# Output weights, attention output, q and k as f16 halves in place of f32r in a recurrent block with a routed attention layer

## Chip, cores and metric

The kernel runs on all eight cores of one Trainium2 chip. Every core has two of the 16 sequences and all of the weights; the cores don't talk to each other. The metric is the device time in microseconds of the slowest core. TensorE's clock has the levels 1.2 and 2.4 GHz; a granted clock of 1.00 in a view is the upper one, 0.50 the lower.

## What is computed

The input is 16 sequences of 1024 tokens with 256 channels. A recurrent block comes first, then a layer norm; an attention layer follows whose projections are chosen by a router with 8 experts, and a second layer norm. Cut to what matters (`m` is the mask of the chosen experts for each token, 0 or 1):

```python
u = x @ Wi.T + bi;  g = sigmoid(x @ Wg.T + bg)
h[t] = g[t] * h[t-1] + (1 - g[t]) * u[t]
x = layernorm(x + h @ Wo.T + bo)

m, routing_weights = router(x)                     # 8 experts
q = einsum('tc,ecd,te->td', x, q_proj, m)          # k and v alike, d = 128
scores = causal(q @ k.T / sqrt(128));  attn = softmax(scores)
attn_out = attn @ v
final = einsum('td,edc,te->tc', attn_out, o_proj, m * routing_weights)
out = layernorm(x + final)
```

## The kernel before

**Split products.** A product that has to be nearly as exact as f32 is computed from two halves of each operand: `high` is the value rounded to a shorter type, `low` what is left of it. `split()` in the TensorE part lists three passes, high by high, low by high and high by low, and `passes()` issues them as three matmuls into the same PSUM bank (line 536, the line under which nearly all of TensorE's work stands in the views). The halves are f16 for the masked input `xm` with the weights `wqkv`, for the router, and for the softmax weights `pt` with `v`; they are f32r (4 bytes an element) for the recurrent block (`xh`, `xl`, `wr`), for the scores (`qk`), and for the output projection (`a` and `wo_e`). For the f16 halves of weights a factor UP = 2**8 is multiplied in and DOWN = 2**-8 taken out later, to keep the low halves in f16's range.

**Tiling.** A core's 2048 tokens are taken in four units of 512 (`u`), the first of them in two chunks, so there are five chunks `c`. Tokens are also counted in tiles of 128, 8 in each sequence (`b`, `j`). The steps that matter here:
- `qkv c e o`: six f16 matmuls (2 halves of the channels, 3 passes), expert `e`, output `o` (q, k, v); they add up over the 8 experts in PSUM banks 0 to 2. 120 such steps.
- `qkv_out u o`: ScalarE writes the high half of q or k (line 796), VectorE the low one (line 1113).
- `score b j`: the scores of tile j against the keys of tiles 0 to j, three passes with up to 512 columns, and one bf16 matmul for the causal mask (line 657). VectorE takes the maximum (line 1125), ScalarE the `exp` (line 813), `p_turn` transposes 128 x 128 blocks on TensorE (line 664), and ScalarE and VectorE split them into `pt` (lines 826, 1135).
- `pv u`, and `pv_tile j` for the last four tiles: the weighted sum over `v`. ScalarE writes its high half into `a` (lines 834, 840), VectorE the low one (lines 1140, 1145).
- `o_proj b j part`: three f32r matmuls of 512 columns, two experts at once. Even parts are scaled and added to the tile in `x1` by VectorE (line 1170), odd ones scaled by ScalarE (line 858, waited for as `side_scaled`) and added by GpSimd (line 1270). `weigh u` makes the factors `cw` from the routing weights and the softmax sums (line 1158).
- `tile_end` and `fin`: the second layer norm (lines 1178 to 1189), and the output's DMA.
- `w_high 3 part`, `w_low 3 part`: the halves of the output weights, on ScalarE (line 728) and VectorE (line 910); their f32 source lies in the buffer of `pt`.

**Order.** One list, `STEPS`, gives the order of all steps; every engine walks through it and issues its own share, so each engine's order is fixed. Semaphores are counted ahead from the same list (`count_banks`). Between `qkv` steps stand the score and output steps of earlier units; in the last line, after the last `qkv`, only the rest of the second sequence is left: its last scores, the four `pv_tile`, the output parts of tiles 4 to 7 and their layer norms.

Of the kernel before, what the change touches and what calls it, by code (L numbers as in the profile page):

```python
# [22 lines left out]
BATCHES, T, C = 16, 1024, 256  # L23
B = BATCHES // CORES
E, D = 8, 128
P = 128
NT = T // P
HT = T // 2
UT = HT // P
# [5 lines left out]
UP = 2.0 ** 8  # L35
DOWN = 2.0 ** -8
QK_SCALE = (DOWN * float(D) ** -0.5, DOWN)
OFF = 1e9
CAUSAL = -3.0e38
X1T_RING, MK_RING, TMP_RING = 3, 4, 3  # L40
# [271 lines left out]
def rglru_moe(nc, x, xt, wig, small, bo, gates, sim, q_proj, k_proj, v_proj, o_proj, out):  # L312
    f32, f32r, f16, bf16 = mybir.dt.float32, mybir.dt.float32r, mybir.dt.float16, mybir.dt.bfloat16
    ALU, ACT, AX = mybir.AluOpType, mybir.ActivationFunctionType, mybir.AxisListType

    with ExitStack() as ctx:  # L316
        def sb(name, shape, dt):
            return ctx.enter_context(nc.sbuf_tensor(name, shape, dt))
# [3 lines left out]
        def sem(name):  # L322
            if name not in sems:
                sems[name] = ctx.enter_context(nc.semaphore(name))
            return sems[name]
# [5 lines left out]
        earlier = sb("earlier", [P, E, E], f32)  # L331
        wr = sb("wr", [P, 2, 3, KC, C], f32r)
        wqkv = sb("wqkv", [P, 2, 3, E, KC, D], f16)
        wo_e = sb("wo_e", [P, 2, E * C], f32r)
        sn = sb("sn", [P, KC, 2 * E], f16)
        sim_sb = sb("sim_sb", [P, KC, E], f32)
        sim_sq = sb("sim_sq", [P, KC, E], f32)
# [27 lines left out]
        gw = sb("gw", [P, B * NT, E], f32)  # L365
# [3 lines left out]
        mk = sb("mk", [P, MK_RING, 2, HT], f16)  # L369
        xm32 = sb("xm32", [P, E * KC * HT], f32)  # L370
        xm = xm32[:, :].bitcast(f16).rearrange("p (r s t) -> p r s t", r=E, s=2 * KC)
        qk = sb("qk", [P, 2, 2, T], f32r)
        vt = sb("vt", [P, HT], f32)
        v = sb("v", [P, 2, NT, D], f16)

# [4 lines left out]
        psums = sb("psums", [P, B * NT], f32)  # L380
        pinv = sb("pinv", [P, B * NT], f32)
        cw = sb("cw", [P, NT, E], f32)
        a = sb("a", [P, 2, HT], f32r)
        tmp = sb("tmp", [P, TMP_RING, C], f32)
        side = sb("side", [P, 2, C], f32)
        vp2 = sb("vp2", [P, B * NT], f32)
# [15 lines left out]
        v_raw, o_raw = (pt32[:, n * 2048:(n + 1) * 2048] for n in range(2))  # L402
# [4 lines left out]
        banks = [psum[n // 2][:, n % 2 * HT:(n % 2 + 1) * HT] for n in range(8)]  # L407

        def wait(eng, name, value):
            if value > 0:  # L410
                eng.wait_ge(sem(name), value)
# [6 lines left out]
        def bank_full(eng, *step):  # L418

            eng.wait_ge(sem(FULL[step][0]), FULL[step][1])  # L420

        def bank_read(eng, *step):

            eng.wait_ge(sem(FREED[step][0]), FREED[step][1])

        def bank_of(*step):
            use = bank_use(step)[0]
            return psum[use[0] // 2] if len(use) == 2 else banks[use[0]]
# [4 lines left out]
        def free_signal(*step):  # L433
            return sem(FREED[step][0])

        def unit(u):

            b, h = divmod(u, 2)
            return b, h, slice(h * HT, (h + 1) * HT), slice(h * UT, (h + 1) * UT)

        def tiles(u):
            return slice(u * UT, (u + 1) * UT)
# [266 lines left out]
        def _(act):  # L709
# [14 lines left out]
            def w_high(n, part):  # L724
                half = slice(part * 1024, (part + 1) * 1024)
                if n == 3:
                    act.wait_ge(sem("o_loaded"), 16)
                    act.activation(wo_e[:, 0, half], o_raw[:, half], ACT.Copy).then_inc(sem("o_high"), 1)
                    return
                act.wait_ge(sem(f"qkv_loaded{n}"), 16)  # L730
                act.activation(wqkv[:, 0, n, :, :, :].rearrange("p e k d -> p (e k d)")[:, half], raw[n][:, half],
                               ACT.Copy, scale=UP).then_inc(sem("qkv_high"), 1)
# [54 lines left out]
            def qkv_out(u, o):  # L787
# [5 lines left out]
                if b:  # L793

                    bank_full(act, "score", b - 1, NT - 1)
                act.activation(qk[:, 0, o, tok], banks[o], ACT.Copy, scale=QK_SCALE[o]).then_inc(sem("qk_high"), 1)

# [31 lines left out]
            def pv(u):  # L829
                if u:  # L830

                    bank_full(act, "o_proj", (u - 1) // 2, ((u - 1) % 2 + 1) * UT - 1, 3)
                bank_full(act, "pv", u)
                act.activation(a[:, 0, :], bank_of("pv", u), ACT.Copy).then_inc(sem("ah_ready"), 1)

            def pv_tile(j):
                q = slice((j % UT) * P, (j % UT + 1) * P)
                bank_full(act, "o_proj", B - 1, j - UT, 3)
                bank_full(act, "pv_tile", j)
                act.activation(a[:, 0, q], bank_of("pv_tile", j)[:, 0:P], ACT.Copy).then_inc(sem("ah_ready"), 1)  # L840

            def o_proj_part(b, j, part):

# [5 lines left out]
                for i in range(2):  # L849
# [5 lines left out]
                    else:  # L855
# [3 lines left out]
                                   scale=cw[:, j, 2 * part + i:2 * part + i + 1]).then_inc(sem("side_scaled"), 1)  # L859

            walk(act, {"w_prep": w_prep, "biases": biases, "gates_tanh": gates_tanh, "w_high": w_high, "x_split": x_split, "tanh": tanh,
                       "h_split": h_split, "x1_turn": x1_turn, "spread": spread, "route_soft": route_soft, "qkv_out": qkv_out,
                       "v_turn": v_turn, "exp": exp, "p_turn": p_turn, "pv": pv, "pv_tile": pv_tile, "o_proj": o_proj_part})

        @block.vector
        def _(dve):
# [39 lines left out]
            def w_low(n, part):  # L906
                half = slice(part * 1024, (part + 1) * 1024)
                if n == 3:
                    dve.wait_ge(sem("o_high"), part + 1)
                    dve.tensor_tensor(wo_e[:, 1, half], o_raw[:, half], wo_e[:, 0, half].bitcast(f32),  # L910
                                      ALU.subtract).then_inc(sem("o_split"), 1)
                    return
                dve.wait_ge(sem("qkv_high"), 3 * part + n + 1)
                high, low = (wqkv[:, s, n, :, :, :].rearrange("p e k d -> p (e k d)")[:, half] for s in range(2))
                dve.scalar_tensor_tensor(low, raw[n][:, half], UP, high, ALU.mult, ALU.subtract).then_inc(sem("w_lows"), 1)
# [149 lines left out]
            def route_max(c):  # L1065
# [3 lines left out]
                dve.tensor_scalar(gated, logit, 0.0, None, ALU.max).then_inc(sem("shift_step"), 1)  # L1069
                dve.tensor_scalar(off, maskb, OFF, -OFF, ALU.mult, ALU.add).then_inc(sem("shift_step"), 1)  # L1070
                wait(dve, "shift_step", SOFT_STEPS * c + 2)
# [36 lines left out]
            def qkv_out(u, o):  # L1108
                if o == 2:
                    return  # L1110
                _, _, tok, _ = unit(u)
                wait(dve, "qk_high", 2 * u + o + 1)
                dve.scalar_tensor_tensor(qk[:, 1, o, tok], banks[o], QK_SCALE[o], qk[:, 0, o, tok].bitcast(f32),
                                         ALU.mult, ALU.subtract).then_inc(sem("qk_split"), 1)

            def v_turn(u):
# [20 lines left out]

            def pv(u):
                wait(dve, "ah_ready", u + 1)
                dve.tensor_tensor(a[:, 1, :], bank_of("pv", u), a[:, 0, :].bitcast(f32), ALU.subtract).then_inc(free_signal("pv", u), 1)  # L1140

            def pv_tile(j):
                q = slice((j % UT) * P, (j % UT + 1) * P)
                wait(dve, "ah_ready", LAST + j % UT + 1)
                dve.tensor_tensor(a[:, 1, q], bank_of("pv_tile", j)[:, 0:P], a[:, 0, q].bitcast(f32),  # L1145
                                  ALU.subtract).then_inc(free_signal("pv_tile", j), 1)

            def weigh(u):

                b, h, _, t4 = unit(u)  # L1150
                bank_read(dve, "score", b, h * UT + 3)
                wait(dve, "gw_ready", FIRST_CHUNK[u + 1])
                dve.reciprocal(pinv[:, tiles(u)], psums[:, tiles(u)]).then_inc(sem("sum_inverted"), 1)
                wait(dve, "sum_inverted", u + 1)

                if b:
                    wait(dve, "side_scaled", 4 * (NT * (b - 1) + (h + 1) * UT))
                dve.tensor_tensor(cw[:, t4, :], gw[:, tiles(u), :], pinv[:, tiles(u)].unsqueeze(2).to_broadcast([P, UT, E]),
                                  ALU.mult).then_inc(sem("weighed"), 1)

            def o_proj_part(b, j, part):

# [22 lines left out]
            def fin(b, j, n):  # L1185
                wait(dve, "fin_rstd", NT * b + j + n)
                for i in range(j, j + n):
                    g = NT * b + i
                    dve.tensor_scalar(x1[:, NT * b + i, :], x1[:, NT * b + i, :], mv[:, g, 0:1], rs2[:, g:g + 1],  # L1189
                                      ALU.subtract, ALU.mult).then_inc(sem("y_ready"), 1)  # L1190

            walk(dve, {"w_prep": w_prep, "sim_square": sim_square, "sim_sum": sim_sum, "sim_norm": sim_norm, "w_low": w_low, "x_split": x_split,
                       "scan_in": scan_in, "scan": scan, "h_split": h_split, "x1_add": x1_add, "ln": ln, "ln_apply": ln_apply, "x1_turn": x1_turn,
                       "norm_root": norm_root, "route_mask": route_mask, "mask_turn": mask_turn, "route_max": route_max,
# [115 lines left out]
```

## Time and profile before

| | us |
|---|---|
| three timed runs | 287.13, 283.07, 286.38 (median 286.38) |
| the profiled execution | 284.47 |
| its slowest core's span (core 7) | 282.8 |
| TensorE busy in it | 260.0 (92%), 1594 matmuls |
| VectorE busy | 213.6 (76%), 487 instructions |
| ScalarE busy | 104.7 (37%) |
| GpSimd busy | 78.3 (28%) |

The span runs from the first to the last instruction of the slowest core; the profiled execution's time has 1.7 us more around it. Matmuls are pipelined, their recorded durations overlap, and a busy TensorE need not be at its peak rate; the distance from one start to the next tells that. In the lists of groups the number behind `x` is the count, then come busy microseconds (overlaps counted once), mean nanoseconds of one, and idle time of the engine before them with what ended it. PEld is TensorE's loading of the stationary operand, which has a lane of its own.

### The profile page before, as it was taken

How to read it: one execution, taken by the hardware profiler on the slowest of the kernel's cores; microseconds unless marked ns; L12 is line 12 of the kernel's file. 1: busy time of each engine (PE TensorE's matmuls, PEld its weight loads, DVE VectorE, ACT ScalarE, POOL GpSimd, SP SyncE). 2: the span in 40 equal slices, each digit the busy share in tenths (PEclk: the TensorE clock that was granted, in tenths of full speed). 3: DMA queues.
4: the chain of work that ended last, by engine and by line, in shares of the span. 5: the costliest groups of instructions: out<-in, count | busy, mean ns of one | idle time of the engine just before them, and what ended most of it. 6: DMA issues, size and time to landing. Idle time of an engine off the chain costs nothing.

```text
span 282.8 us, 4563 instructions; the slowest of 8 cores (276.4 to 282.8 us)
## 1 busy us (share of the span) xinstructions
PE 260.0 (92%) x1594; PEld 176.8 (63%) x1594; DVE 213.6 (76%) x487; ACT 104.7 (37%) x222; POOL 78.3 (28%) x110
## 2 busy tenths in 40 slices
PE   6673999999987999999999999999999999999981
PEld 2662889889873555765765655555656555747860
DVE  3489799989949886699579784967457764678795
ACT  2555654121341342434433431224543223355640
POOL 4286350043000300042430200414214243221565
PEclk9797799999997999999999999999999999999998
DMA  5779931140082000220000000500002000022001
GB/s 101 201 209 287 266 109 30 49 76 0 5 124 101 0 0 2 91 59 2 2 0 0 2 0 1 151 1 1 0 2 74 0 2 0 0 76 75 1 31 45
DMA packets 12886, 15.41 MB, mean 55 GB/s; under 512 B 1472, under 2 KB 9024, under 8 KB 12864
## 3 DMA queue, kind: packets, MB, share of 16 engines
q1 hardware_dynamic: 12864, 15.12, 19.9%
q8 instruction: 13, 0.21, 0.3%
q14 instruction: 9, 0.07, 0.1%
HBM read 12.99 MB, written 2.13 MB: 53 GB/s over the span
## 4 chain that ended last, share of the span: by engine, by line
PE 65%; DVE 3%; ACT 0%; issue 0%; POOLq 0%; POOL 0%; DVEq 0%
PE banks L536 60%; PE banks L664 3%; DVE x L1170 2%; PE banks L643 1%; PE banks L588 1%; DVE x L1178 1%; PE banks L657 0%; DVE st L1180 0%; DVE x L1189 0%; ACT vt L791 0%; POOLq L316 0%; ACT p L813 0%; DVE mv L1183 0%; DVE pt L1135 0%; POOL vp L1276 0%
## 5 line engine op out<-in xcount | busy, mean ns | idle before, releaser
L536 PE MATMUL banks<-xm,wqkv 128*128 128x512 f16 (+1 forms) x720 | 134.7, 339 | 0.0
L536 PEld LDWEIGHTS banks<-xm,wqkv 128*128 128x128 f16 x720 | 68.1, 98 | 51.5 <-issue 7.9
L1270 POOL TENSOR_TENSOR side<-side,tmp 128x256 f32<-128x256 f32 x48 | 38.3, 799 | 126.4 <-ACT tmp L858 123.5
L536 PE MATMUL banks<-wo_e,a 128*128 128x512 f32 x192 | 54.3, 418 | 0.8 <-DVE a L1145 0.7
L1105 DVE TENSOR_TENSOR xm<-x1t,mk 128x2048 f16<-128x2048 f16 (+1 forms) x40 | 40.3, 1038 | 5.9 <-DMA mk<-mask_rows 4.9
L1170 DVE SCALAR_TENSOR_TENSOR x<-banks,cw,x 128x256 f32<-128x256 f32 x64 | 30.9, 483 | 17.8 <-PE banks L536 14.0
L536 PEld LDWEIGHTS banks<-wo_e,a 128*128 128x128 f32 x192 | 35.3, 189 | 10.7 <-DVE a L1145 1.2
L858 ACT ACTIVATE tmp<-banks,cw 128x256 f32<-128x256 f32 x48 | 20.6, 472 | 23.2 <-issue 12.2
L536 PE MATMUL banks<-xh,wr 128*128 128x512 f32 (+1 forms) x80 | 23.5, 383 | 3.2 <-DVE xl L922 3.2
L1135 DVE TENSOR_TENSOR pt<-banks,pt 128x512 f16<-128x512 f32 (+3 forms) x24 | 13.3, 553 | 13.2 <-ACT pt L826 13.0
L826 ACT ACTIVATE pt<-banks 128x512 f16<-128x512 f32 (+3 forms) x24 | 11.7, 489 | 25.8 <-PE banks L664 24.9
L813 ACT ACTIVATE p<-banks,negmax 128x128 f32<-128x128 f32 (+7 forms) x16 | 11.8, 740 | 21.3 <-DVE negmax L1125 21.3
L536 PEld LDWEIGHTS banks<-xh,wr 128*128 128x128 f32 x80 | 15.1, 212 | 5.5 <-issue 3.6
L536 PE MATMUL banks<-qk 128*128 128x512 f32 (+3 forms) x72 | 17.2, 371 | 0.0
L858 ACT ACTIVATE side<-banks,cw 128x256 f32<-128x256 f32 x16 | 7.6, 473 | 25.4 <-PE banks L536 18.0
L1250 POOL TENSOR_TENSOR vp<-mv,epsilons 128x4 f32<-128x4 f32 (+1 forms) x5 | 1.9, 376 | 53.1 <-DVE mv L982 53.1
L536 PE MATMUL banks<-xl,wr 128*128 128x512 f32 (+1 forms) x40 | 14.9, 373 | 0.0
L664 PE MATMUL banks<-ident,p 128*128 128x128 f32 x72 | 12.0, 276 | 3.1 <-ACT p L813 3.1
L1125 DVE TENSOR_REDUCE negmax<-banks 128x1 f32<-128x128 f32 (+7 forms) x16 | 12.0, 753 | 2.9 <-PE banks L657 2.9
L536 PE MATMUL banks<-wr,xh 128*128 128x256 f32 x64 | 12.8, 301 | 1.1 <-DVE xl L959 1.1
L536 PEld LDWEIGHTS banks<-qk 128*128 128x128 f32 x72 | 12.3, 195 | 2.3 <-issue 0.4
L536 PE MATMUL banks<-pt,v 128*128 128x128 f16 (+3 forms) x126 | 12.8, 257 | 0.0
(138 smaller groups left out, 322.4 us busy)
## 6 DMA issues: line engine op xcount, KB each, us to landing
mk<-mask_rows SPq DMA_DIRECT2D x12, 256.0 KB, 4.4
x<-x SPq DMA_DIRECT2D x4, 512.0 KB, 10.5
y<-x SPq DMA_DIRECT2D x3, 512.0 KB, 2.9
pt<-o_proj SPq DMA_DIRECT2D x1, 1024.0 KB, 10.4
hbuf<-xt SPq DMA_DIRECT2D x4, 256.0 KB, 4.7
p<-w_mixer SPq DMA_DIRECT2D x3, 256.0 KB, 6.2
xm<-xt SPq DMA_DIRECT2D x4, 128.0 KB, 5.4
xm<-xt SPq DMA_DIRECT2D x2, 256.0 KB, 9.6
```

The source lines that it names most:

```text
L536: r = pe.matmul(dst, lhsT=w, rhs=m, start=first and n == 0, stop=last and n == len(pairs) - 1)
L588: r = pe.transpose(bank_of("x1_turn", c, k)[:, n * P:(n + 1) * P], x1[:, g, k * P:(k + 1) * P], ident[:, :])
L643: r = pe.transpose(bank_of("v_turn", u)[:, j * P:(j + 1) * P], vt[:, j * P:(j + 1) * P], ident[:, :])
L664: r = pe.transpose(bank_of("p_turn", b, j, part)[:, n * P:(n + 1) * P], p32[:, j % 2, kt * P:(kt + 1) * P], ident[:, :])
L813: act.activation(p32[:, j % 2, 0:w], bank_of("score", b, j)[:, 0:w], ACT.Exp, bias=negmax[:, g:g + 1], accum_out=psums[:, g:g + 1]).then_i ...
L826: act.activation(pt[:, 0, UT * part:UT * part + n, (j % UT) * P:(j % UT + 1) * P], bank_of("p_turn", b, j, part)[:, 0:n * P].rearrange("p ...
L858: act.activation(dst, bank_of("o_proj", b, j, part)[:, i * C:(i + 1) * C], ACT.Copy, scale=cw[:, j, 2 * part + i:2 * part + i + 1]).then_i ...
L1105: dve.tensor_tensor(xm[:, e, :, tok], x1t[:, u % X1T_RING, :, tok], mk[:, e // 2, e % 2, tok].unsqueeze(1).to_broadcast([P, 2 * KC, tok.st ...
L1125: dve.reduce_max(negmax[:, g:g + 1], bank_of("score", b, j)[:, 0:w], AX.X, negate=True).then_inc(sem("max_found"), 1)
L1135: dve.tensor_tensor(dst[:, 1], bank_of("p_turn", b, j, part)[:, 0:n * P].rearrange("p (n q) -> p n q", n=n), dst[:, 0], ALU.subtract).then ...
L1170: dve.scalar_tensor_tensor(x1[:, NT * b + j, :], bank_of("o_proj", b, j, part)[:, i * C:(i + 1) * C], cw[:, j, 2 * part + i:2 * part + i + ...
L1270: pool.tensor_tensor(side[:, j % 2, :], side[:, j % 2, :], tmp[:, n % TMP_RING, :], ALU.add).then_inc(sem("side_added"), 1)
```

## The change

The output weights `wo_e`, the attention output `a`, and `qk` are f16 tiles now. The low halves, which were plain subtractions where no factor was in play, become `scalar_tensor_tensor`, (source x factor) - high. The output weights carry the factor UP, `a` the new factor A_SCALE = 2**-4, and `weigh` multiplies `cw` by DOWN / A_SCALE, which takes both out again. Passes, matmuls, their shapes, the order of steps and all semaphores stay.

```diff
+A_SCALE = 2.0 ** -4
-        wo_e = sb("wo_e", [P, 2, E * C], f32r)
+        wo_e = sb("wo_e", [P, 2, E * C], f16)
-        qk = sb("qk", [P, 2, 2, T], f32r)
+        qk = sb("qk", [P, 2, 2, T], f16)
-        a = sb("a", [P, 2, HT], f32r)
+        a = sb("a", [P, 2, HT], f16)
 # w_high, ScalarE
-                    act.activation(wo_e[:, 0, half], o_raw[:, half], ACT.Copy).then_inc(sem("o_high"), 1)
+                    act.activation(wo_e[:, 0, half], o_raw[:, half], ACT.Copy, scale=UP).then_inc(sem("o_high"), 1)
 # pv, ScalarE (pv_tile alike)
-                act.activation(a[:, 0, :], bank_of("pv", u), ACT.Copy).then_inc(sem("ah_ready"), 1)
+                act.activation(a[:, 0, :], bank_of("pv", u), ACT.Copy, scale=A_SCALE).then_inc(sem("ah_ready"), 1)
 # w_low, VectorE
-                    dve.tensor_tensor(wo_e[:, 1, half], o_raw[:, half], wo_e[:, 0, half].bitcast(f32),
-                                      ALU.subtract).then_inc(sem("o_split"), 1)
+                    dve.scalar_tensor_tensor(wo_e[:, 1, half], o_raw[:, half], UP, wo_e[:, 0, half],
+                                             ALU.mult, ALU.subtract).then_inc(sem("o_split"), 1)
 # qkv_out, VectorE
-                dve.scalar_tensor_tensor(qk[:, 1, o, tok], banks[o], QK_SCALE[o], qk[:, 0, o, tok].bitcast(f32),
+                dve.scalar_tensor_tensor(qk[:, 1, o, tok], banks[o], QK_SCALE[o], qk[:, 0, o, tok],
                                          ALU.mult, ALU.subtract).then_inc(sem("qk_split"), 1)
 # pv, VectorE (pv_tile alike)
-                dve.tensor_tensor(a[:, 1, :], bank_of("pv", u), a[:, 0, :].bitcast(f32), ALU.subtract).then_inc(free_signal("pv", u), 1)
+                dve.scalar_tensor_tensor(a[:, 1, :], bank_of("pv", u), A_SCALE, a[:, 0, :], ALU.mult, ALU.subtract).then_inc(free_signal("pv", u), 1)
 # weigh, VectorE
-                dve.tensor_tensor(cw[:, t4, :], gw[:, tiles(u), :], pinv[:, tiles(u)].unsqueeze(2).to_broadcast([P, UT, E]),
-                                  ALU.mult).then_inc(sem("weighed"), 1)
+                dve.scalar_tensor_tensor(cw[:, t4, :], gw[:, tiles(u), :], DOWN / A_SCALE, pinv[:, tiles(u)].unsqueeze(2).to_broadcast([P, UT, E]),
+                                         ALU.mult, ALU.mult).then_inc(sem("weighed"), 1)
```

## Rows read from the trace of the kernel before

**Rows 1.** The page: span, engines' busy time, shares of the last chain by line
```profile
span 282.8 us, 4563 instructions; the slowest of 8 cores (276.4 to 282.8 us)
...
PE 260.0 (92%) x1594; PEld 176.8 (63%) x1594; DVE 213.6 (76%) x487; ACT 104.7 (37%) x222; POOL 78.3 (28%) x110
...
PE banks L536 60%; PE banks L664 3%; DVE x L1170 2%; PE banks L643 1%; PE banks L588 1%; DVE x L1178 1%; PE banks L657 0%; DVE st L1180 0%; DVE x L1189 0%; ACT vt L791 0%; POOLq L316 0%; ACT p L813 0%; DVE mv L1183 0%; DVE pt L1135 0%; POOL vp L1276 0%
```

**Rows 2.** List of TensorE's waits: total us, times, longest us
```profile
PE banks L664 <- ACT p L813: 3.1, 1, 3.1
...
PE banks L536 <- DVE a L1145: 0.7, 1, 0.7
```

**Rows 3.** Stretches in us from the start: length, busy us, granted clock (PEclk), DMA
```profile
86.80:90.20 3.40, 3.40 (x11) 1.74 (x12) 3.30 (x9) 0.94 (x4) 0.00 (x0) 0.50 0.05 15
90.20:256.20 166.00, 165.79 (x878) 98.91 (x876) 121.27 (x263) 57.17 (x126) 40.10 (x51) 1.00 0.06 20
```

**Rows 4.** Span and mean granted clock of a core
```profile
core 0: 276.4 us, clock 0.975
```

**Rows 5.** Timeline of TensorE's matmuls near 170 us: start, length, instructions
```profile
170.28 4.05 PE L536 MATMUL banks<-xm,wqkv 128*128 128x512 f16 x18
174.16 0.22 PE L609 MATMUL banks<-identb,maskb 128*128 128x128 bf16 x1
```

**Rows 6.** The same timeline, 190 to 200 us
```profile
191.62 1.47 PE L536 MATMUL banks<-xm,wqkv 128*128 128x512 f16 x6
192.73 1.75 PE L536 MATMUL banks<-wo_e,a 128*128 128x512 f32 x6
194.33 1.47 PE L536 MATMUL banks<-xm,wqkv 128*128 128x512 f16 x6
```

**Rows 7.** Groups of instructions by form: the loads of the stationary operand
```profile
L536 PEld LDWEIGHTS banks<-xm,wqkv 128*128 128x128 f16 x720 | 68.1, 98 | 51.5 <-issue 7.9 <-DVE xm L1105 0.3 <-DVE wqkv L915 0.2
...
L536 PEld LDWEIGHTS banks<-wo_e,a 128*128 128x128 f32 x192 | 35.3, 189 | 10.7 <-DVE a L1145 1.2 <-issue 1.0
```

**Rows 8.** Timeline of TensorE's matmuls, 253 to 262 us: the widest score tile
```profile
256.77 1.63 PE L536 MATMUL banks<-qk 128*128 128x512 f32 x6
258.25 0.23 PE L657 MATMUL banks<-causal,identb 128*128 128x128 bf16 x1
```

**Rows 9.** Groups by form: conversions on VectorE and ScalarE; the last row from line 1158's view
```profile
L1113 DVE SCALAR_TENSOR_TENSOR qk<-banks,qk 128x512 fp32r<-128x512 f32 x8 | 5.3, 682 | 0.9 <-ACT qk L796 0.9
...
L1119 DVE TENSOR_TENSOR v<-banks,v 128x512 f16<-128x512 f32 x4 | 2.7, 686 | 2.2 <-ACT v L804 2.2
...
L910 DVE TENSOR_TENSOR wo_e<-pt,wo_e 128x1024 fp32r<-128x1024 f32 x2 | 2.4, 1217 | 0.0
L915 DVE SCALAR_TENSOR_TENSOR wqkv<-pt,wqkv 128x1024 f16<-128x1024 f32 x2 | 2.4, 1204 | 0.0
L804 ACT ACTIVATE v<-banks 128x512 f16<-128x512 f32 x4 | 2.4, 597 | 2.3 <-PE banks L643 2.3
...
L1140 DVE TENSOR_TENSOR a<-banks,a 128x512 fp32r<-128x512 f32 x3 | 2.1, 685 | 0.0
...
L834 ACT ACTIVATE a<-banks 128x512 fp32r<-128x512 f32 x3 | 1.8, 597 | 8.6 <-PE banks L536 8.6
...
L1158 DVE TENSOR_TENSOR cw<-gw,pinv x4: 191/192/193, 114.3 to 261.4; 128x32 f32<-128x32 f32 x4
```

**Rows 10.** The chain that ended last, in order of time: start, length, what
```profile
266.34 1.41 PE banks L536 x6
...
273.38 2.38 PE banks L536 x9
```

**Rows 11.** Timeline of all engines, 238 to 252 us
```profile
241.28 0.23 PE L657 MATMUL banks<-causal,identb 128*128 128x128 bf16 x1
...
242.47 0.79 ACT L813 ACTIVATE p<-banks,negmax 128x640 f32<-128x640 f32 x1 [3.41 <-DVE negmax L1125]
...
244.28 0.60 PE L664 MATMUL banks<-ident,p 128*128 128x128 f32 x4
```

More of the change, by code:

```diff
@@ L839, in pv_tile @@
                 bank_full(act, "pv_tile", j)
-                act.activation(a[:, 0, q], bank_of("pv_tile", j)[:, 0:P], ACT.Copy).then_inc(sem("ah_ready"), 1)
+                act.activation(a[:, 0, q], bank_of("pv_tile", j)[:, 0:P], ACT.Copy, scale=A_SCALE).then_inc(sem("ah_ready"), 1)
             def o_proj_part(b, j, part):
@@ L1144, in pv_tile @@
                 wait(dve, "ah_ready", LAST + j % UT + 1)
-                dve.tensor_tensor(a[:, 1, q], bank_of("pv_tile", j)[:, 0:P], a[:, 0, q].bitcast(f32),
-                                  ALU.subtract).then_inc(free_signal("pv_tile", j), 1)
+                dve.scalar_tensor_tensor(a[:, 1, q], bank_of("pv_tile", j)[:, 0:P], A_SCALE, a[:, 0, q],
+                                         ALU.mult, ALU.subtract).then_inc(free_signal("pv_tile", j), 1)
             def weigh(u):
```

## Prediction

> **What bounds the kernel now.** I read the page first. TensorE is busy for 92% of the span, and the chain that ended last runs for 60% of the span through the one line that issues every split product (L536) [rows 1]. A busy share alone would not decide it, since matmuls overlap, so the next view was the list of TensorE's waits. It holds 3.1 us for the first `exp` and 0.7 us for the last half of `a`, and beside these only waits of the first 80 us [rows 2]. Behind the first of the two the clock was granted at 0.50 (1.2 GHz) for 3.4 us, and from 90.2 to 256.2 us TensorE was busy 165.79 of 166.00 us at a granted clock of 1.00 (2.4 GHz) [rows 3]. So in that long middle TensorE sets the pace, and each nanosecond taken from its spacing of matmuls counts unless another engine turns up late in its place. The page's span line has cores from 276.4 to 282.8 us, and the time is that of the slowest [rows 1, 4].
>
> **What the change touches.** The same three passes (high by high, low by high, high by low) are issued in the same order, at the same places, with the same waits. What alters is the type of two families of products: the output projection (16 tiles, 4 parts, 3 passes: 192 matmuls of 512 columns) and the scores (16 tiles: 72 matmuls, of which 36 have 512 columns and 36 have 128, 256 or 384). q and k, `a` and `wo_e` shrink by half in SBUF, which costs and frees no time. No DMA, queue place or semaphore is moved, so nothing new is queued behind a wait.
>
> **Output projection.** The spacing of matmuls is read from start to start, since their durations overlap. A pure f16 run of 18 matmuls (512 columns) takes from 170.28 to 174.16 us: 3.88 / 18 = 0.2156 us each [rows 5]. A stretch of 6 such f16 and 6 f32r matmuls of the output projection takes from 191.62 to 194.33 us: 2.71 us [rows 6]. Less 6 x 0.2156 = 1.29 this leaves 1.42 for six, 0.236 us each. I measure over both groups, because the first f32r matmul of a group is recorded early and long. The surplus of f32r is 0.236 - 0.2156 = 0.0205 us a matmul, and 192 x 0.0205 = 3.9 us for all.
> What that surplus consists of is suggested by the weight loads: 189 ns for an f32r tile, 98 ns for an f16 tile [rows 7]. A load of 189 ns almost fills the 215.6 ns of an f16 product, and something of it may stick out; one of 98 ns is hidden wholly, as the qkv products show. So f16 in these products should have the qkv spacing: gain 3.9 us. Bounds: nothing, if something else than the type spaces them; above, 192 x 0.091 = 17.5 us if every load stood bare, which the spacing of 0.236 us excludes, so 3.9 is itself the upper end.
> The Trainium skill ("TensorE: Matmul & The Clock Gate", section "Back-to-back issue gap") gives the spacing as columns by 2.4 GHz plus 2.5 ns, which would be 216 ns for 512 columns, with no term for the type. For f16 the trace agrees (215.6 ns); for f32r it does not (236 ns). By the rule the sum of this part would be nil, by the trace it is 3.9 us; the measurement decides, and I go by it.
>
> **Scores.** The last and widest row of tiles issues six 512-column products from 256.77 to 258.25 us: 1.48 us, against 6 x 0.2156 = 1.29 in f16 [rows 8]. That is at most 0.18 us for six; at the surplus of the output projection it is 6 x 0.0205 = 0.12. For the 36 wide products I take 0.0205 each: 0.7 us. For the 36 narrow ones the trace has no f16 twin. Below: nothing. Above: the full difference of the loads, 36 x 0.091 = 3.3 us, since fewer columns hide less. They are nearest in kind to the wide ones, of which I take the same 0.0205: 0.7 us. Scores together: 1.4 us.
>
> **The edits on VectorE and ScalarE** I price at nothing, from pairs of the same shape with either type. The split of q and k into f32r takes 682 ns and that of v into f16 686; that of `a` takes 685 as a plain subtraction, and the scaled form in its place is the form of q and k, 682 [rows 9]. The high half costs 597 ns as f32r and 597 as f16. The low half of a weight slab costs 1217 ns as subtraction and 1204 in the scaled form with f16 out [rows 9]. `weigh` gets a multiplication more in an instruction of 191 ns, four times [rows 9]; were each doubled it would be 0.8 us, but in no other pair here does the scaled form cost over 4 ns more, and the work lies beside TensorE's. No cover is needed for the rest, as the terms are nil; if each of the 19 conversions (8 of q and k, 7 of `a`, 4 `weigh`) were 0.05 us dearer on the path it would cost 1 us, the lower end.
>
> **What of this reaches the end.** 3.9 + 1.4 = 5.3 us come off TensorE. Two deductions and one addition:
> 1. The last tiles. The chain leaves TensorE at 266.34 + 1.41 = 267.75 us for VectorE, which adds up the tiles, and returns for only 9 matmuls at 273.38 [rows 10]. Eight groups of three come after 267.75; five of them have no effect: 5 x 3 x 0.0205 = 0.3 us lost.
> 2. The crowded stages, 198 to 207 and 236 to 267 us, in which scores, `exp`, transposes and output projection follow each other closely. A score ends at 241.28 us, its maximum and its `exp` (242.47 us, 0.79 long) follow, and the transposes that depend on it start at 244.28 [rows 11]. Two output groups lie in between, so TensorE would come to that point 0.12 us earlier while VectorE and ScalarE do not: part of the gain turns into a wait. 13 output groups (0.8 us) and eight score tiles (0.7 us) lie in these stages. Half of it lost (between none and all) is 0.75 us; half, since the same engines wait for TensorE elsewhere in them.
> 3. Addition: where a group stands behind a true wait, its first load is bare and 0.09 us shorter. Some two or three places: 0.2 us.
> The sum is 5.3 - 0.3 - 0.75 + 0.2 = 4.4 us. The profiled execution took 284.47 us (282.8 span, 1.7 around it), 1.9 below the median of the three timed runs, 286.38; I take the middle of these two, 285.4, as the level: 285.4 - 4.4 = 281.0 us. Against the median alone it would be 282.0.
>
> **Rivals.**
> A. *As summed*: a gain of 3.2 to 5.4 us, 280.0 to 282.2 us. For it: over 160 TensorE-paced microseconds nearly without a wait. Against it: nothing but the crowded stages. Chance 0.52.
> B. *More*: the narrow score products give towards their upper bound (up to 2.6 us more than counted), or the slowest core meets its wait of 3.1 us [rows 2] shorter. Core 0, which shows a span of 276.4, is 6.4 us quicker than the slowest with the same work [rows 1, 4]. For it: fewer columns take less time and so hide less of a load. Against: that wait, near 86 us, comes before any output product. Gain 5.5 to 8: 277.4 to 279.9 us. Chance 0.22.
> C. *TensorE's gain becomes waits*: VectorE and ScalarE, with their work unchanged, set the pace in more than the crowded stages, or f16 products next to f32 transposes keep the old spacing. Gain 0 to 3 us: 282.4 to 285.4 us. For it: the transposes at 244.28 [rows 11]; against it: TensorE stood still for only 0.21 of the 166 us [rows 3]. Chance 0.18, of which 0.04 for the case that the type has no part in the spacing and nothing is gained (285.4 us), which rows 5 and 6 speak against. That case is what the rule of the section "Back-to-back issue gap" in the Trainium skill's page "TensorE: Matmul & The Clock Gate" comes to.
> D. *Slower*: the denser f16 stream lowers the granted clock in the middle. Its place is the 166 us now at 1.00; its price is read from the 3.4 us at 0.50 [rows 3], in which matmuls take twice as long, so 3.4 us of half clock cost 1.7. It cancels the gain at 2 x 4.4 = 8.8 us of half clock, and makes the kernel slower by 2% (5.7 us) at 2 x 10.1 = 20 us, about 291 us. Against it: qkv products, the bulk of these 166 us, are f16 already and hold 1.00. Chance 0.08.
> The Trainium skill (same page, in its part on the clock gate) warns of a limiter that holds a die at 13/16 of the clock when three or more of its cores run dense matmuls. By that rule 166 us would become 204, a time near 320 us; in the trace of before, with eight cores at work, no such level shows in the middle (1.00), and it weighs only inside rival D.
>
> **How the numbers follow.** Predicted: 281.0 us. For eight in ten, A with B's and C's nearer parts: from 278.0 to 285.5; A's own range is 280.0 to 282.2, and the three runs of before lie 4 us apart, which is why I don't go narrower. Some 2% of 286.38, or 5.7 us, is what a measurement of this kernel can tell from no change. A's best end lies just short of it (5.4), so of A's 0.52 about 0.12 goes over the line by the scatter of runs, and of B's 0.22 about 0.20: faster 0.32. Slower by over 2% is D, 0.08. The rest, 0.60, is within 2%.
>
> **What the profile of the changed kernel would show.** Right: the output projection's loads at 98 ns in place of 189, and 6 qkv plus 6 output matmuls in 2.59 us where it was 2.71. The six wide score products in about 1.3 us. TensorE's granted clock still 1.00 from 90 to 250 us. Conversions within 10 ns of before. New small waits for `exp` and for `side_scaled` between 198 and 267 us, under 1 us in sum; the end of TensorE's middle 4 to 5 us earlier. Wrong: an f16 group that still takes 0.236 us a matmul (C), waits over 2 us in sum after 90 us (C), score groups shorter than six qkv matmuls' worth of gain (B), or a clock below 1.00 in the middle (D).

## The result, and the profile after

The changed kernel takes 281.18 us (median of 4 runs, 279.96 to 282.20), the kernel before in the same comparison 285.98 (283.07 to 287.13). The ratio is 0.988, with a 95% interval of 0.984 to 0.992: a gain of about 1.2%, clear of no change and under the 2% line; it stands for 3.5 us (2.2 to 4.7), while the two medians lie 4.8 apart. In a later comparison of the same two kernels it was 0.985 (0.981 to 0.989). Forecast were 281.0 us, in a range of 278.0 to 285.5, and "within 2%" as the likeliest.

The page of the changed kernel (its lines are numbered one higher: L537 is L536 of before) answers to [rows 1], and the list of TensorE's waits to [rows 2]:

```profile
span 278.8 us, 4563 instructions; the slowest of 8 cores (272.8 to 278.8 us)
...
PE 255.6 (92%) x1594; PEld 157.0 (56%) x1594; DVE 213.9 (77%) x487; ACT 104.7 (38%) x222; POOL 79.4 (28%) x110
```

```profile
PE banks L665 <- ACT p L814: 2.5, 1, 2.5
...
PE banks L537 <- DVE a L1146: 1.1, 1, 1.1
...
PE banks L537 <- DVE pt L1136: 0.4, 1, 0.4
```

TensorE is busy 4.4 us less and the span is 4.0 shorter; VectorE and ScalarE work as long as before. The wait for the last `a` is 1.1 us for 0.7. That for `pt` is 0.37 us for 0.12; the list of before shows no wait that short. TensorE comes to these places earlier, the others don't.

The stretches of [rows 3]; the half clock is at 88.2 us here, and the middle still holds 1.00, though all but the recurrent block and the f32 transposes is 16 bits wide there:

```profile
88.20:91.60 3.40, 3.40 (x9) 1.16 (x8) 3.26 (x11) 0.56 (x2) 0.00 (x0) 0.50 0.05 17
91.60:256.00 164.40, 163.60 (x901) 85.98 (x900) 123.11 (x266) 58.82 (x129) 40.80 (x51) 1.00 0.07 23
```

TensorE's timeline at the place of [rows 6], and at that of [rows 8]:

```profile
190.41 1.46 PE L537 MATMUL banks<-xm,wqkv 128*128 128x512 f16 x6
191.71 1.46 PE L537 MATMUL banks<-wo_e,a 128*128 128x512 f16 x6
193.00 1.24 PE L537 MATMUL banks<-xm,wqkv 128*128 128x512 f16 x5
...
253.44 1.46 PE L537 MATMUL banks<-qk 128*128 128x512 f16 x6
254.74 0.22 PE L658 MATMUL banks<-causal,identb 128*128 128x128 bf16 x1
```

Six qkv and six output matmuls take 193.00 - 190.41 = 2.59 us, where it was 2.71, and the six wide score matmuls 1.30 for 1.48: both families have the spacing of the qkv products, 0.216 us. For the scores, 1.48 us overstates what f32r cost: the first f32r matmul of a group is recorded early, and this reading, like the prediction's, begins with it (more on this under the first experiment). Loads and conversions, by form ([rows 7, 9]):

```profile
L537 PEld LDWEIGHTS banks<-wo_e,a 128*128 128x128 f16 x192 | 18.1, 98 | 22.9 <-issue 2.3
...
L1114 DVE SCALAR_TENSOR_TENSOR qk<-banks,qk 128x512 f16<-128x512 f32 x8 | 5.3, 683 | 0.8 <-ACT qk L797 0.8
...
L911 DVE SCALAR_TENSOR_TENSOR wo_e<-pt,wo_e 128x1024 f16<-128x1024 f32 x2 | 2.4, 1217 | 0.0
...
L729 ACT ACTIVATE wo_e<-pt 128x1024 f16<-128x1024 f32 x2 | 2.1, 1048 | 0.0
```

**A measure with less scatter.** The time of a whole run moves by 1% with what the cores meet in their first 90 us, which the change does not touch. From the first output matmul to the end of a core the traces agree within 0.2 us on nearly all cores. The view of `wo_e`'s instructions has the first start behind the durations; before on core 7, after on core 3:

```profile
L536 PE MATMUL banks<-wo_e,a x192: 388/396/588, 117.1 to 276.0; 128*128 128x512 f32 x192
```

```profile
L537 PE MATMUL banks<-wo_e,a x192: 376/379/390, 117.3 to 272.1; 128*128 128x512 f16 x192
```

Before, this stretch is 282.8 - 117.1 = 165.7 us; after, 278.8 - 117.3 = 161.5. The change gains 4.2 us in it. I call it the *late stretch*; expectations that speak of a mark near 91 us mean the same stretch with 20.6 us more in front, which is alike in both kernels (of the first four score tiles only the fourth lies behind that mark; none is in the late stretch).

### The profile page after: what moved, and what is told of

Same layout as the page of the kernel before. It is cut to its first block, busy times and chain, and to the rows that moved or that the text cites. A ratio compares the mean times of both kernels' runs of the same rounds, so it can differ in the third digit from the quotient of the medians.

```text
span 278.8 us, 4563 instructions; the slowest of 8 cores (272.8 to 278.8 us)
## 1 busy us (share of the span) xinstructions
PE 255.6 (92%) x1594; PEld 157.0 (56%) x1594; DVE 213.9 (77%) x487; ACT 104.7 (38%) x222; POOL 79.4 (28%) x110
## 4 chain that ended last, share of the span: by engine, by line
PE 63%; DVE 4%; issue 1%; ACT 1%; POOLq 0%; POOL 0%; DVEq 0%
PE banks L537 58%; PE banks L665 3%; DVE x L1171 2%; PE banks L644 1%; PE banks L589 1%; DVE x L1179 1%; DVE st L1181 0%; DVE x L1190 0%; PE banks L658 0%; DVE pt L1136 0%; ACT p L814 0%; ACT vt L792 0%; POOLq L317 0%; DVE mv L1184 0%; POOL vp L1277 0%
## 5 line engine op out<-in xcount | busy, mean ns | idle before, releaser
L537 PE MATMUL banks<-xm,wqkv 128*128 128x512 f16 (+1 forms) x720 | 135.0, 339 | 1.2 <-DVE wqkv L916 1.2
L537 PEld LDWEIGHTS banks<-xm,wqkv 128*128 128x128 f16 x720 | 69.9, 98 | 52.4 <-issue 2.8
L1271 POOL TENSOR_TENSOR side<-side,tmp 128x256 f32<-128x256 f32 x48 | 38.9, 811 | 121.7 <-ACT tmp L859 118.8
L537 PE MATMUL banks<-wo_e,a 128*128 128x512 f16 x192 | 46.7, 379 | 1.5 <-DVE a L1146 1.1
L537 PEld LDWEIGHTS banks<-wo_e,a 128*128 128x128 f16 x192 | 18.1, 98 | 22.9 <-issue 2.3
L859 ACT ACTIVATE tmp<-banks,cw 128x256 f32<-128x256 f32 x48 | 20.6, 471 | 22.2 <-issue 11.4
L537 PE MATMUL banks<-xh,wr 128*128 128x512 f32 (+1 forms) x80 | 24.2, 392 | 2.6 <-DVE xl L923 1.7
L537 PEld LDWEIGHTS banks<-xh,wr 128*128 128x128 f32 x80 | 15.2, 214 | 5.7 <-issue 2.5
L537 PE MATMUL banks<-xl,wr 128*128 128x512 f32 (+1 forms) x40 | 15.1, 376 | 0.0
L537 PE MATMUL banks<-qk 128*128 128x512 f16 (+3 forms) x72 | 14.0, 326 | 0.1
L537 PE MATMUL banks<-wr,xh 128*128 128x256 f32 x64 | 12.4, 293 | 1.2 <-DVE maskt L1064 0.7
L537 PE MATMUL banks<-pt,v 128*128 128x128 f16 (+3 forms) x126 | 12.8, 257 | 0.0
L665 PEld LDWEIGHTS banks<-ident,p 128*128 128x128 f32 x72 | 8.5, 141 | 7.1 <-ACT p L814 3.1
```

Of the source, the lines that this page charges most:

```text
L537: r = pe.matmul(dst, lhsT=w, rhs=m, start=first and n == 0, stop=last and n == len(pairs) - 1)
L665: r = pe.transpose(bank_of("p_turn", b, j, part)[:, n * P:(n + 1) * P], p32[:, j % 2, kt * P:(kt + 1) * P], ident[:, :])
L859: act.activation(dst, bank_of("o_proj", b, j, part)[:, i * C:(i + 1) * C], ACT.Copy, scale=cw[:, j, 2 * part + i:2 * part + i + 1]).then_i ...
L1271: pool.tensor_tensor(side[:, j % 2, :], side[:, j % 2, :], tmp[:, n % TMP_RING, :], ALU.add).then_inc(sem("side_added"), 1)
```

## Experiments

**The two parts by themselves.** The kernel before, with only q and k in f16:

```diff
-        qk = sb("qk", [P, 2, 2, T], f32r)
+        qk = sb("qk", [P, 2, 2, T], f16)
```

> The kernel before with q and k alone as f16 halves; output weights and attention output stay f32r. My theory (TensorE's spacing is what is gained, by 20 ns for each of 72 score matmuls, 1.4 us, half of the second sequence's share lost to waits): 1.1 us faster than before, ratio 0.996, and six score matmuls of 512 columns in 1.29 us. Rival B (narrow score products give towards their bound of 3.3 us): 2.5 us or more faster. Rival C (waits take it): under 0.4 us.

and the changed kernel with q and k back in f32r:

```diff
-        qk = sb("qk", [P, 2, 2, T], f16)
+        qk = sb("qk", [P, 2, 2, T], f32r)
```

> The other part alone: output weights and attention output as f16 halves with their factors, q and k stay f32r. My theory: 192 x 0.0205 = 3.9 us off TensorE, 0.3 lost in the last tiles and 0.4 in the crowded stages, 3.2 to 3.4 us faster than before, ratio 0.988. The two parts together then make up the whole change, 4.4. Rival C: at most 2 us, with new waits of TensorE on VectorE or ScalarE.

Measured: the scores alone 284.92 us, ratio 0.996 (0.993 to 1.000); the output alone 283.29, ratio 0.989 (0.984 to 0.994). The late stretch on core 2, each from the core's span and its first output matmul:

```profile
core 2 of [0, 1, 2, 3, 4, 5, 6, 7], span 275.5 us
...
L536 PE MATMUL banks<-wo_e,a x192: 388/396/588, 110.9 to 268.8; 128*128 128x512 f32 x192
```

```profile
core 2 of [0, 1, 2, 3, 4, 5, 6, 7], span 271.2 us
...
L537 PE MATMUL banks<-wo_e,a x192: 376/379/391, 108.7 to 264.4; 128*128 128x512 f16 x192
```

That is 164.6 and 162.5 us: 1.1 us from the scores, 3.2 from the output projection, 4.3 in sum against 4.2 for both. The parts add, and both lie near the forecast sizes. In e1, cores 0 and 5 show 164.0 and 164.1 us in place of 164.5 to 164.8; on core 0 the wait for the last `a` was 0.2 us and not 0.7. Rival B asked for 2.5 us or more, which is excluded.

The even split, 20 ns for each score product, is not what happened. Both kernels issue the same 1594 matmuls in the same order, so their starts can be paired. Here is core 2, before and then e1, at the three products of 128 columns of score tile (1, 0), and at the wide tile (0, 7), from the f32 transposes in front of it to the qkv products behind it:

```profile
193.55 0.52 PE L536 MATMUL banks<-qk 128*128 128x128 f32 x3
193.91 0.23 PE L657 MATMUL banks<-causal,identb 128*128 128x128 bf16 x1
...
156.50 0.60 PE L588 MATMUL banks<-ident,x 128*128 128x128 f32 x4
...
158.84 0.38 PE L536 MATMUL banks<-xm,wqkv 128*128 128x512 f16 x1
```

```profile
191.87 0.33 PE L536 MATMUL banks<-qk 128*128 128x128 f16 x3
192.03 0.22 PE L657 MATMUL banks<-causal,identb 128*128 128x128 bf16 x1
...
154.80 0.60 PE L588 MATMUL banks<-ident,x 128*128 128x128 f32 x4
...
157.16 0.38 PE L536 MATMUL banks<-xm,wqkv 128*128 128x512 f16 x1
```

The three narrow products take 0.16 us where they took 0.36; the wide tile, with the f32 transposes in front of it, takes 2.36 where it took 2.34, so nothing was gained there: inside it the spacing is that of f16, but from the start of the transposes to the first product it is 1.01 us (155.81 - 154.80) and no longer 0.81. The other tile of six wide products, (1, 7), takes 2.26 us for 2.28, counted in the same way. So each 128-column product gained three times what was forecast, in the direction of rival B, and the two wide-only tiles next to nothing, as one clause of rival C had it for products next to f32 transposes. Up to the wait for `pt` the scores had gained (242.43 - 112.25) - (239.81 - 110.90) = 1.27 us; that wait then grew from 0.12 to 0.37 us and took 0.25 back.

**Where the surplus of f32r comes from.** The prediction put it down to weight loads that stick out. Cutting each output matmul into two of 256 columns doubles the loads and keeps the columns:

```diff
-                passes(bank_of("o_proj", b, j, part), pairs).then_inc(full_signal("o_proj", b, j, part), 1)
+                for i in range(2):
+                    r = passes(bank_of("o_proj", b, j, part)[:, i * C:(i + 1) * C], [(at, w[:, i * C:(i + 1) * C]) for at, w in pairs])
+                r.then_inc(full_signal("o_proj", b, j, part), 1)
```

> The kernel before with every output matmul of 512 columns cut into two of 256, f32r as before: 384 matmuls and weight loads in place of 192. Theory of the prediction (the surplus of 20.5 ns comes with each f32r weight load of 189 ns, which sticks out beside the stream): with 256 columns, 108 ns, a load of 189 ns would stick out far, a spacing of about 0.19 us, 384 x 0.19 = 73 us for 45, over 20 us slower. Milder form (20.5 ns a load, whatever its length): 0.129 us spacing, 384 x 0.0205 = 7.9 us surplus for 3.9, 4 us slower than before. Rival (the surplus comes with the columns that stream as f32r, 4% of each): 0.118 us spacing or less, time within 1 us of before.

> The control: the changed kernel with the same cut of the output matmuls into two of 256 columns. Both theories: spacing 0.108 to 0.109 us as in the 256-column qkv products, the time within 1 us of the changed kernel, so that what the cut does in f32r alone is the load's doing.

Measured: f32r 286.35 us, ratio to before 1.001 (0.995 to 1.006), late stretch 166.0 us on core 2; f16 283.01, ratio 0.989 (0.980 to 0.998), late stretch 161.8. TensorE's timeline of the f32r form (core 5), and of the f16 form (core 2):

```profile
193.62 1.47 PE L536 MATMUL banks<-xm,wqkv 128*128 128x512 f16 x6
194.74 1.78 PE L536 MATMUL banks<-wo_e,a 128*128 128x256 f32 x12
196.36 1.47 PE L536 MATMUL banks<-xm,wqkv 128*128 128x512 f16 x6
```

```profile
196.06 1.47 PE L537 MATMUL banks<-wo_e,a 128*128 128x256 f16 x12
197.37 1.46 PE L537 MATMUL banks<-xm,wqkv 128*128 128x512 f16 x6
```

In f32r the 12 halves take 196.36 - 193.62 - 1.29 = 1.45 us, 0.121 us each; in f16 1.31, 0.109 each. The surplus is 0.012 us for 256 columns where it was 0.0205 for 512. From 256 columns up it goes mostly with the columns, not with the number of loads: 192 loads more, with 189 ns each by the groups, cost the late stretch 0.3 us, and in f16 the same cut costs 0.3 us too.

```profile
L536 PEld LDWEIGHTS banks<-wo_e,a 128*128 128x128 f32 x384 | 49.4, 189 | 3.9 <-issue 1.0 <-DVE a L1147 0.2
```

Loads of 189 ns go by every 121 ns here: they overlap one another (384 x 0.189 = 72.6 us in 49.4 us of busy time), and their recorded duration is no price. Both forms in which the load was to be the cause, 0.19 us and 0.129 us a matmul, are refuted for these products; what slows such an f32r stream by some 10% is not settled, and the stationary and the moving operand were not tried apart. For 128 columns e3 says nothing: there three f32r products took 0.36 us, 0.12 each, hardly less than products of 256 columns, and 0.16 in f16. That would fit a load that can't follow the one before sooner than about 0.12 us, which no run here tests.

**How much of TensorE's time arrives.** The same saving, 13 x 0.2156 = 2.80 us, at three places of the changed kernel, by leaving out pass 2 of 3 in 13 output groups:

```diff
+                if b == 0 and j < 3 or (b, j, part) == (0, 3, 0):    # e7: 117 to 141 us
+                    pairs = pairs[0::2]
```

> The changed kernel with the third matmul left out (low half of the attention output) of 13 output groups... in detail: pass 2 of 3, the low half of the output weights, is left out in 13 groups between 117 and 141 us, so the output lacks that term there. 13 x 0.2156 = 2.80 us less on TensorE, in the open stage. My theory: nearly all of it arrives, 2.5 to 2.8 us less than the changed kernel (ratio to the kernel before 0.978). Rival C (VectorE and ScalarE pace this stage, in which VectorE is busy 86%): under 1.4 us arrives.

> The same cut, pass 2 of 3 left out, in 13 output groups of the crowded stages (198 to 207 and 236 to 267 us) of the changed kernel; the output lacks that term there. Again 2.80 us less on TensorE. My theory as predicted (half is lost there): 1.4 us less than the changed kernel, the rest as new waits of TensorE between 236 and 267 us. Rival (crowding costs nothing): 2.8 us less, as in the open stage. Rival (all lost): 0.

> The cut of 13 matmuls (pass 2 of 3 left out in 13 output groups, so the output lacks that term there) in a third place of the changed kernel, 210 to 229 us. From 91 us on the changed kernel took 182.1 us on every core; the same cut near 117 to 141 us gave 181.5 and in the crowded stages 181.1, of 2.80 us taken off TensorE. If VectorE is what held the other two, this stage, where VectorE is busy two thirds of the time, lets 2 us or more arrive: 180 us or less from the same mark. If nearly the whole kernel is paced by chains through several engines, about 181 again.

| | late stretch, core 2 | arrives of 2.80 |
|---|---|---|
| changed kernel | 161.5 | |
| 117 to 141 us (e7) | 272.9 - 112.0 = 160.9 | 0.6 |
| crowded stages, 198 to 207 and 236 to 267 us (e8) | 280.2 - 119.7 = 160.5 | 1.0 |
| 210 to 229 us (e9) | 268.0 - 107.9 = 160.1 | 1.4 |

The timed runs: e7 282.57 us, ratio to before 0.990 (0.987 to 0.994); e8 281.42, ratio 0.988 (0.982 to 0.993); e9 281.04, its four runs from 276.45 to 316.71, so without an interval. None is told from the changed kernel by them; in e7 two of the eight cores also fell to half clock for 3.4 us at 132 us, after TensorE's new wait, and lost 1.6 us more there (late stretch 162.5). The expectations failed: 2.5 to 2.8 us were expected to arrive in the open stage, 1.4 in the crowded ones, 2 or more at the third place. TensorE's waits say where the rest went; e7, then e9, both on core 2:

```profile
130.87 0.39 PE L537 MATMUL banks<-wr,xh 128*128 128x256 f32 x1 [2.08 <-DVE xl L962]
```

```profile
PE banks L537 <- ACT tmp L861: 1.2, 1, 1.2
```

In e7 2.08 us of the 2.80 turn into one wait for the low half of the recurrent state (`h_split 4`), which VectorE makes; in e9 1.2 us into a wait for a bank that ScalarE reads out. In e8 the list of core 2 has 0.6 us of that kind and 0.3 for `exp`, both absent in the changed kernel, and 0.4 more for the last `a`; that is 1.3 of the 1.8 us lost. VectorE's timeline in e7 has no pause before that low half:

```profile
125.55 0.99 DVE L1173 SCALAR_TENSOR_TENSOR x<-banks,cw,x 128x256 f32<-128x256 f32 x2
126.46 0.74 DVE L935 SCALAR_TENSOR_TENSOR vbuf<-banks,bias_ig,vbuf 128x512 f32<-128x512 f32 x1
127.29 1.28 DVE L952 TENSOR_TENSOR_SCAN hbuf<-gbuf,hlast,vbuf 128x512 f32<-128x512 f32 x1
128.50 0.40 DVE L1181 TENSOR_TENSOR x<-x,side 128x256 f32<-128x256 f32 x1
128.93 0.43 DVE L1183 BATCH_NORM_STATS2 st<-x 128x6 f32<-128x256 f32 x1
129.46 0.18 DVE L1186 BATCH_NORM_AGGREGATE mv<-st 128x2 f32<-128x6 f32 x1
129.56 1.26 DVE L962 TENSOR_TENSOR xl<-hbuf,xh 128x512 fp32r<-128x512 f32 x2
```

**Is it VectorE's order?** e7 with two steps moved:

```diff
-qkv 2 6 1 | o_proj 0 1 3 | o_proj 0 2 0 | scan_in 4 1 | scan 4 1
-qkv 2 5 0 | tile_end 0 0 | h_split 4 0 | h_split 4 1 | qkv_out 1 0
+qkv 2 6 1 | scan_in 4 1 | scan 4 1 | o_proj 0 1 3 | o_proj 0 2 0
+qkv 2 5 0 | h_split 4 0 | h_split 4 1 | tile_end 0 0 | qkv_out 1 0
```

> The kernel with the cut near 117 to 141 us, in which TensorE waits 2.1 us for VectorE's low half of the recurrent state (h_split 4), while VectorE had worked without a pause since 113 us. Only the order is altered: the last scan goes ahead of one tile's sums, and tile_end 0 0 goes behind h_split 4. If VectorE's queue is the cause, that low half comes about 1 us earlier, the wait falls to about 1.1 us, and the stretch from 91 us to the end from 181.5 to about 180.5 us. If the cause is the chain gate, tanh, scan itself, or the output group in front, nothing changes.

```profile
129.22 0.51 PE L537 MATMUL banks<-wr,xh 128*128 128x256 f32 x2 [1.02 <-DVE xl L962]
```

The wait on core 2 is 1.02 us for 2.08, and the late stretch 271.3 - 111.4 = 159.9 us, 1.0 less than in e7. The timed median is 280.21 us, ratio to before 0.984 (0.979 to 0.988). So VectorE's queue is what holds this place, and its order decides how much of a saving arrives. Like e7, this kernel leaves out the product with the low half of the output weights in 13 groups. Whether the new order gains anything without that cut was not run.

**What the slowest core meets before.** In the profiles of before and of the changed kernel, on four cores TensorE waits for the first `exp` near 86 us, because VectorE in front of it waits for mask rows (two transfers of 256 KB). These are underway for 5.6 to 7.5 us there, for 3.1 to 4.0 on the other four, and some of the waiting cores fall to half clock behind it. The input load (two of 256 KB as well) is issued 2.1 us behind the rows. On the changed kernel's core 3, VectorE:

```profile
85.05 1.23 DVE L1106 TENSOR_TENSOR xm<-x1t,mk 128x2048 f16<-128x2048 f16 x1 [3.18 <-DMA mk<-mask_rows]
```

```diff
-qkv 2 1 2 | x_load 4 | exp 0 1 | score 0 2 | exp 0 2 | route_max 2
+qkv 2 1 2 | exp 0 1 | score 0 2 | exp 0 2 | route_max 2
-qkv 2 3 2 | mask_load 2 3
+qkv 2 3 2 | mask_load 2 3 | x_load 4
 # in x_load, SP
+                if c == 4:
+                    wait(sp, "xm_ready", E * 2 + 2)
```

> The changed kernel; the load of the last unit's input is issued by SP only after the third chunk's second masked input is made, and not at about 80 us. In both profiles four of the eight cores wait 1.7 to 3.1 us near 83 us for mask rows whose transfer takes 6 to 7 us in place of 3.3, one core of each pair 0/1, 2/3, 4/5, 6/7; on some of them half a clock follows. Theory (those rows compete with the input load of the neighbour core): the rows land in under 4.5 us on all cores, the wait is gone, the slowest core comes near the quick ones, 3 to 4 us faster than the changed kernel. Rival (they compete with the neighbour's mask rows, or the input now comes late for its own split near 92 us): no gain, or a new wait of TensorE near 95 us.

> The same delay of the input load in the kernel before, f32r left as it was. Theory: 3 to 4 us faster than before, as with the changed kernel, so the two gains add. Rival: no gain, as above.

> The changed kernel as it stands, run on the same chip as the three kernels beside it, as their yardstick. Expected 0.984 to 0.988 of the kernel before.

> The changed kernel with the input load of the last unit delayed, as before, now beside the changed kernel on one chip. If the wait for mask rows near 83 us on one core of each pair is what the delay takes away: 2 to 3 us faster than the changed kernel, ratio to the kernel before 0.975 to 0.980. If the earlier 2.5 us were scatter: the same as the changed kernel.

Measured: the changed kernel with the later load 278.69 us, ratio to before 0.975 (0.968 to 0.982); the kernel before with it 283.96, ratio 0.991 (0.988 to 0.995). Side by side on one chip: the changed kernel 282.02 us, ratio 0.985 (0.981 to 0.989), with the later load 278.92, ratio 0.975 (0.971 to 0.979). The intervals don't meet: 3.1 us faster, and 2.5% faster than the kernel before. The late stretch is 161.5 us as before (275.2 - 113.7 on core 2), so the gain lies ahead of it. The theory holds only in part: side by side, TensorE's wait for the first `exp` is on two cores in place of four, and on those, cores 0 and 1, it is still there. TensorE's and VectorE's on core 1:

```profile
PE banks L667 <- ACT p L816: 2.2, 1, 2.2
...
84.69 1.23 DVE L1108 TENSOR_TENSOR xm<-x1t,mk 128x2048 f16<-128x2048 f16 x1 [2.94 <-DMA mk<-mask_rows]
```

No core falls to half clock after 40 us there until its last matmuls. On these two cores the rows still took 5.9 to 6.4 us, though both cores' input loads were issued 9.7 us later. So an input load is not needed for rows to be late. The rival in the expectation, that the two cores' mask rows are in each other's way, fits this (both cores issue theirs at 78.5 us, each by its own count) and is not tested. Whether the neighbour's input load or the core's own was in the way on the others was not separated, nor how much of the 3.1 us is this wait and how much the half clock behind it. This version computes all that the kernel before computes and beats both.

## Why the prediction held, step by step

**What bounds the kernel.** TensorE's spacing did set the pace of the middle, as [rows 3] were read, and the gain came from it. But "each nanosecond counts unless another engine turns up late" was weighed for too few places. A list of waits shows who was late; it doesn't show who was nearly late. At 136.72 us before, TensorE's `x1_sum 4` began 0.71 us behind the end of VectorE's low half; after, 0.18 us behind it:

```profile
134.75 1.26 DVE L959 TENSOR_TENSOR xl<-hbuf,xh 128x512 fp32r<-128x512 f32 x2
...
136.72 0.39 PE L536 MATMUL banks<-wr,xh 128*128 128x256 f32 x2
```

```profile
134.73 1.26 DVE L960 TENSOR_TENSOR xl<-hbuf,xh 128x512 fp32r<-128x512 f32 x2
...
136.17 0.59 PE L537 MATMUL banks<-wr,xh 128*128 128x256 f32 x2
```

VectorE is as late in both kernels; the change used up the slack of this place nearly to the end, and e7 shows that what is saved beyond it turns into a wait. Of its 13 cut groups 11 stand in front of this place, 11 x 0.2156 = 2.37 us; less the slack of 0.18 that is 2.19, and the wait is 2.08. The two groups behind it and the slack, 0.43 + 0.18 = 0.61 us, are the 0.6 that arrive. So rival C was not absent: it begins just where this change stops.

**Output projection.** Size nearly right: 3.9 us were to come off TensorE. By e2 3.2 arrive, as e2's expectation had it (3.2 to 3.4); with the 0.4 us by which its wait for the last `a` grew, about 3.6 came off. The spacing fell from 0.236 to 0.216 us as read. Wrong, for these products, is the step "what that surplus consists of": it was said that something of a load of 189 ns may stick out. e3 shows that the surplus goes mostly with the columns and that doubled loads cost next to nothing. The forecast didn't suffer, since its number was the measured spacing and not the load. On the rule of the Trainium skill ("TensorE: Matmul & The Clock Gate", section "Back-to-back issue gap"), columns by 2.4 GHz plus 2.5 ns: its 216 ns holds here for f16, and the trace of before has 236 for f32r; the rule taken for both types would have forecast nothing.

**Scores.** 1.4 us were summed for 72 products; the 60 of them in the late stretch took 1.27 off TensorE, and 1.1 arrive by e1. So the size is right, and that is in part luck: the equal 20 ns for wide and narrow products was a choice between 0 and 3.3 us, and the paired starts show three times as much for 128 columns and about nothing for the two tiles of wide products alone.

**Conversions.** At nothing, rightly: 683 ns for 682, 1217 for 1217 in the scaled f16 form, 1048 for the high half. VectorE's sum is 213.9 for 213.6 us.

**What reaches the end.** 4.4 us were forecast; the late stretch shows 4.2. Where the rest stayed can be read from the length of a stretch less TensorE's busy time in it. Before (core 7) TensorE is busy throughout from 117.1 to 236 us; then:

```profile
236.00:267.00 31.00, 30.63 (x197) 20.91 (x196) 22.17 (x52) 15.39 (x36) 8.33 (x13) 1.00 0.10 35
267.00:276.30 9.30, 8.57 (x55) 6.47 (x53) 8.45 (x21) 4.46 (x12) 6.68 (x12) 1.00 0.09 31
```

After (core 3) it is busy throughout from 117.3 to 197 and from 205 to 233 us; the rest:

```profile
197.00:205.00 8.00, 7.87 (x51) 4.61 (x51) 3.18 (x8) 4.68 (x15) 1.07 (x2) 1.00 0.01 2
233.00:263.50 30.50, 29.84 (x198) 16.66 (x197) 22.24 (x52) 15.46 (x36) 8.46 (x13) 1.00 0.11 35
263.50:272.40 8.90, 7.77 (x54) 3.90 (x51) 8.20 (x21) 4.29 (x12) 6.40 (x12) 1.00 0.10 32
```

TensorE stands still for 0.37 + 0.73 = 1.10 us before and for 0.13 + 0.66 + 1.13 = 1.92 after. So some 4.2 + 0.8 = 5.0 us came off it (5.3 were summed, 0.25 of them in front of the stretch), and 0.8 turned into waits: 0.4 in the crowded stages, where 0.75 had been taken off, and 0.4 in the last tiles, where it was 0.3. The 0.2 us of the addition does not show. The places of the loss are those that the prediction named, and its net deduction of 0.85 us comes near the 0.8 only because the half taken for the crowded stages, for which no row stood, was too large by about what the addition put back.

What the prediction had wrong is how far this carries. It named "nothing but the crowded stages" as what speaks against a full gain, and counted the open stages as free. They were free for the 0.5 us that this change saves up to 136 us; for 2.80 us, the cuts give 1.0 in the crowded stages and only 0.6 in the open one near 130 us.

That the forecast of 281.0 us lies 0.2 us from the measured 281.18 is luck: the level of 285.4 was put between two readings 1.9 us apart, and the runs of one kernel lie 2 to 4 us apart.

**Rival D.** No fall of the clock in the middle on any core of the changed kernel's first profile but the one behind the old wait at 88 us: 1.00 from 91.6 to 256 us on the slowest core. The limiter at 13/16 of which the Trainium skill warns ("TensorE: Matmul & The Clock Gate", part on the clock gate) shows in no stretch of it: the granted clock is 1.00 or 0.50 throughout. In e7 two cores fell to half clock after TensorE had waited for 2.08 us. All eight cores waited as long there, and six of them stayed at 1.00; so the wait went ahead of the fall but does not by itself bring it about, and nothing here points to a denser stream.

## What to carry to other kernels

Price a change of type by the distance between starts of neighbouring matmuls in the same trace, over a whole group of each kind, and not by recorded durations of loads. Before counting a saving of the pacing engine in full, go through the places where it takes over another engine's result and read how long that result had been ready: a list of waits is blind to slack of half a microsecond, and the smallest slack caps what the next saving brings. Compare stretches between two marks that the change encloses, when the run's start scatters by more than the effect.

## What the hardware showed that was not expected

- A load of the stationary operand in f32r is recorded with 189 ns, yet in e3 the loads follow each other at a distance of 121 ns, and twice as many of them lengthen the late stretch by 0.3 us, as in f16 (e4).
- Three f32r products of 128 columns took 0.36 us, in f16 0.16 (e1): at that width f32r takes more than twice the time, at 256 and 512 columns a tenth more.
- An f32r stream of matmuls is 9% to 11% slower than f16 with the same columns at full clock: 0.236 to 0.216 us at 512 columns, 0.121 to 0.109 at 256.
- With an input load issued 2.1 us behind mask rows of the same size, the rows landed after 5.6 to 7.5 us on four of eight cores; with the load issued 5 to 8 us later, the kernel is 3.1 us faster, though on one pair of cores the rows were late all the same.
